# Five stages of a four-layer decoder in Bass: row strips for 64-wide heads, a bias folded into a matrix, and gates taken into the exponential

**Trace summary.** The page is one execution under the profiler, slowest core; times in us unless marked ns, Lnnn a source line. Parts: engine busy times, 40 slices in busy tenths (PEclk is TensorE's granted clock), DMA queues, the critical chain, the costliest instruction groups (busy, mean ns, idle before and its releaser), DMA issues. The chain is left out here.

```text
span 4997.1 us, 90315 instructions
## 1 busy us (share of the span) xinstructions
PE 3581.9 (72%) x28501; PEld 2648.4 (53%) x28501; DVE 3131.3 (63%) x5955; ACT 2404.7 (48%) x9569; POOL 2159.8 (43%) x2543
## 2 busy tenths in 40 slices
PE   7969677676679799971989223763999947369356
PEld 5646344465568577761656212563777723146356
DVE  6847588699957455557978622333666649878412
ACT  6959422344324477760469200221677722169235
POOL 3544288567634222221745054353232216545253
PEclk8979899888889899995989656886999969779578
DMA  6024100100000000000000510465000013120057
GB/s 82 2 38 57 31 1 1 42 1 1 1 11 2 21 4 4 4 2 3 3 13 10 92 40 29 138 191 163 1 0 0 0 43 105 44 42 2 13 196 253
DMA packets 365314, 210.42 MB, mean 42 GB/s; under 512 B 216339, under 2 KB 337452, under 8 KB 363668
## 3 DMA queue, kind: packets, MB, share of 16 engines
q1 hardware_dynamic: 351396, 180.67, 14.4%
q0 software_dynamic: 13568, 25.41, 1.5%
HBM read 156.40 MB, written 54.30 MB: 42 GB/s over the span
## 5 line engine op out<-in xcount | busy, mean ns | idle before, releaser
L2024 POOL TENSOR_TENSOR l1x_Sx<-l1x_Sx,l1x_sm 128x512 f32<-128x512 f32 x128 | 133.5, 1043 | 376.4 <-DVE l1x_sm L2167 376.4
L2024 POOL TENSOR_TENSOR l3a_Sx<-l3a_Sx,l3a_sm 128x512 f32<-128x512 f32 x128 | 133.5, 1043 | 353.5 <-DVE l3a_sm L2167 353.5
L2948 POOL DMA_INDIRECT l2f_results<-l2f_b_ys,l2f_b_xb x160 | 155.3, 971 | 217.3 <-DVE l2f_b_ys L2936 167.8
L1297 POOL TENSOR_TENSOR l0f_c_Z<-l0f_c_Z,l0f_c_shiftT 128x1024 f32<-128x1024 f32 x64 | 178.5, 2818 | 157.9 <-ACT l0f_c_shiftT L1219 157.9
L1175 PE MATMUL l0f_c_Y<-l0f_val,l0f_c_Z 128*128 128x128 f32 x1024 | 156.3, 325 | 113.7 <-DVE l0f_c_Z L1271 113.7
L1175 PEld LDWEIGHTS l0f_c_Y<-l0f_val,l0f_c_Z 128*128 128x128 f32 x1024 | 152.1, 240 | 120.2 <-DVE l0f_c_Z L1271 120.2
L2226 ACT ACTIVATE l3a_Sx<-l3a_Sx,l3a_nmx 128x128 f32<-128x128 f32 x512 | 199.2, 393 | 17.6 <-DVE l3a_nmx L2161 17.4
L2226 ACT ACTIVATE l1x_Sx<-l1x_Sx,l1x_nmx 128x128 f32<-128x128 f32 x512 | 200.1, 401 | 14.5 <-DVE l1x_nmx L2161 14.5
L1028 PE MATMUL l0f_acc<-l0f_d_xk,l0f_d_Z 128*128 128x128 f32 x1024 | 144.9, 285 | 82.9 <-POOL l0f_d_Z L995 82.6
L1028 PEld LDWEIGHTS l0f_acc<-l0f_d_xk,l0f_d_Z 128*128 128x128 f32 x1024 | 124.1, 191 | 149.5 <-POOL l0f_d_Z L995 148.8
L1098 ACT ACTIVATE l0f_d_Z<-l0f_d_Z 128x512 f32<-128x512 f32 x128 | 80.6, 630 | 242.2 <-POOL l0f_d_Z L990 242.2
(11 more groups left out here) (712 smaller groups left out, 12361.3 us busy)
## 6 DMA issues: line engine op xcount, KB each, us to landing
l3f_b_W<-in_l3f_we SPq DMA_DIRECT2D x72, 514.0 KB
l2f_b_W<-in_l2f_w SPq DMA_DIRECT2D x160, 192.0 KB
l3x_Mb<-l3x_dram_max SPq DMA_DIRECT2D x32, 512.0 KB, 3.4
l2f_sorted<-l2f_blank SPq DMA_DIRECT2D x1, 10400.0 KB, 58.6
l2f_b_xb<-l2f_sorted SPq DMA_DIRECT2D x40, 260.0 KB
l2f_o_y<-l2f_results SPq DMA_DIRECT2D x8, 1024.0 KB, 5.3
l3f_sorted<-l3f_blank SPq DMA_DIRECT2D x1, 4680.0 KB
l3f_b_xb<-l3f_sorted SPq DMA_DIRECT2D x18, 260.0 KB
```

Of the source, the lines that this page charges most:

```text
L1297: pool.tensor_tensor(piece(g, i), piece(g, i), bcast_mid(shiftT[:, g % 2, :], 4), ALU.subtract).then_inc(sub_done, 1)
L2024: pool.tensor_tensor(quad(Sx, s, q), quad(Sx, s, q), bcast_in(sm[:, s, 4 * q:4 * q + 4], P), ALU.mult).then_inc(w_done, 1)
L2948: pool.indirect_dma_start(Ys[:, :], bass.IndirectOffsetOnAxis(slot(j)[:, P:P + 1].bitcast(I32), 0), ys[:, j % 4, :], None, bounds_check=NB ...
```

**Old kernel.**

| | before |
|---|---|
| measured, median of 3 | 5007.74 us (5003.48 to 5016.55) |
| the profiled execution's own time, its span | 4999.0 us, 4997.1 us |
| busy: PE, DVE, ACT, POOL | 3581.9, 3131.3, 2404.7, 2159.8 us |
| dispatching softmax, start to end | 587 to 931 us |
| combining softmax | 958 to 1412 us |
| cross-attention of layer 1 | 1673 to 2229 us |
| causal attention of layer 3 | 3491 to 4024 us |
| gated attention, its second part | 4104 to 4314 us |

**Computes.**

```python
# L0 ffn: 64 experts x 32 slots = 2048 slots, on u = layernorm(x), phi_w (2048, 128)
logits = u @ phi_w.T + phi_b              # 32 batches x 128 tokens x 2048 slots
dispatch = softmax over the 32 slots of each expert      # mixes u into the slots
combine = softmax over the 64 experts, for each of the 32 slot numbers
# L1 xattn: 16 heads of 64, queries from u, keys and values from ctx, all with biases
# L3 attn: the same form, causal, keys and values from u, no biases
scores = einsum('bhqd,bhkd->bhqk', q, k) * scale
attn = softmax(scores, axis=-1)
out = einsum('bhqk,bhkd->bhqd', attn, v)
x = x + out.transpose(0, 2, 1, 3).reshape(B, S, H * dk) @ Wf.T + bf
# L3 xattn: 8 heads of 16, gates csum and itilde per head and token
Fmat = csum[..., :, None] - csum[..., None, :]
Dtilde = where(tril, Fmat, -inf) + itilde[..., None, :]
D = exp(Dtilde - max(Dtilde, axis=-1))
Ctilde = einsum('bhid,bhjd->bhij', qh, kh) * D / TAU
```

**Patch.** It does five things.

- Wide attention: the keys are stored densely, and each head's scores are a product of its own in one of two strips of 64 rows of TensorE, the two strips in turn into two banks of PSUM. A step has two halves in place of four quarters. The output product and the residual addition of batch b-2 are done in step b (before: of b-1). With biases, VectorE copies the queries with their bias in place of ScalarE, and the output bias is added to x by GpSimd in place of a product with a row of ones. The loop is entered after four steps in place of two.
- Slots, both stages: the bias phi_b goes into the matrix. The features of a layernormed token sum to zero, so the last row of phi is subtracted from all rows and replaced by the bias, and the last row of the turned tokens is one.
- Dispatching softmax: ScalarE copies three of four quarters of the logits out of PSUM (before: VectorE, with the bias). For the first quarter VectorE takes the maximum and subtracts it straight from PSUM.
- Combining softmax: one copy of 512 columns in place of two activations with bias; the maximum is taken pair by pair, one operand from PSUM; the inverse stays in PSUM, so that normalising reads one operand from there; all but the last sum moves from VectorE to GpSimd; products follow quarter by quarter.
- Gated attention: the mask is added to the gates by GpSimd before the exponential, and ScalarE takes exp(gate - value), one activation for each head; VectorE keeps only the weighting.

```diff
-def pipeline(eng, step):
+def pipeline(eng, step, lead=2):
...
-    step(1, 1, True, True, True)
-    with eng.Fori(0, PAIRS) as i:
-        step((i, 2), 0, True, True, True)
-        step((i, 3), 1, True, True, True)
+    for b in range(1, lead):
+        step(b, b % 2, True, True, True)
+    with eng.Fori(0, (NB - 2 - lead) // 2) as i:
+        step((i, lead), 0, True, True, True)
+        step((i, lead + 1), 1, True, True, True)
...
@@ -968,149 +971,181 @@
+                def subtract(b, q):
+                    wait(pool, max_done, 3 * b + q)
+                    part = by_expert(quarter(b, q))
+                    pool.tensor_tensor(part, part, bcast_in(mx[:, b % 2, q, :], PER), ALU.subtract).then_inc(sub_done, 1)
...
-                def add_max(b, s, q):
-                    wait(dve, tail_mm, count(b, 4, -4))
-                    wait(dve, l_mm, count(b, 4, q + 1))
-                    part = slice(q * 512, (q + 1) * 512)
-                    nc.vector.tensor_tensor(Z[:, s, part], L[q % 2][:, :], phi_b[:, part], ALU.add).then_inc(add_done, 1)
-                    wait(dve, add_done, count(b, 4, q + 1))
-                    nc.vector.tensor_reduce(mx[:, s, q, :], quarter(s, q), AXX, ALU.max).then_inc(max_done, 1)
...
+                def first_quarter(b):
+                    wait(dve, l_mm, 4 * b + 1)
+                    nc.vector.tensor_reduce(mx[:, b % 2, 0, :], by_expert(L[0][:, :]), AXX, ALU.max).then_inc(first_max, 1)
+                    wait(dve, first_max, b + 1)
+                    wait(dve, tail_mm, 4 * b - 7)
+                    nc.vector.tensor_tensor(by_expert(quarter(b, 0)), by_expert(L[0][:, :]),
+                                            bcast_in(mx[:, b % 2, 0, :], PER), ALU.subtract).then_inc(first_sub, 1)
+
+                def maxima(b, q):
+                    wait(dve, ev_done, 3 * b + q)
+                    nc.vector.tensor_reduce(mx[:, b % 2, q, :], by_expert(quarter(b, q)), AXX,
+                                            ALU.max).then_inc(max_done, 1)
...
+                def evict(b, q):
+                    wait(act, tail_mm, 4 * b - 7 + q)
+                    wait(act, l_mm, 4 * b + q + 1)
+                    nc.scalar.copy(quarter(b, q), L[q][:, :]).then_inc(ev_done, 1)
...
+            sp.dma_start(phiX[:, :], d["l0f_phiT"]).then_inc(phi_in, 16)
+            sp.dma_start(last[:, :], d["l0f_phiT"][P - 1:P].to_broadcast([P, SLOTS])).then_inc(phi_in, 16)
+            sp.wait_ge(minus_done, 1)
+            sp.dma_start(phiX[P - 1:P, :], d["l0f_phi_b"].rearrange("(a n) -> a n", a=1)).then_inc(row_in, 16)
+            sp.wait_ge(row_in, 16)
...
+            pool.memset(XT[:, :], 1.0)
...
+            dve.wait_ge(phi_in, 32)
+            nc.vector.tensor_tensor(phiX[:, :], phiX[:, :], last[:, :], ALU.subtract).then_inc(minus_done, 1)
...
@@ -1118,90 +1153,88 @@
-                    for c in (2 * q, 2 * q + 1):
-                        ins = nc.scalar.activation(Z[:, g % RING, c, :], L[q % 2][:, (c % 2) * TOK:(c % 2 + 1) * TOK],
-                                                   ACT.Identity, bias=phi_col[:, c:c + 1])
-                    ins.then_inc(ev_done, 1)
+                    nc.scalar.copy(pair(g, q), bank(g, q)).then_inc(ev_done, 1)
...
-                    nc.vector.tensor_tensor(top[:, 0:4, :], piece(g, 0), piece(g, 1), ALU.max).then_inc(max_steps, 1)
...
+                def pair_max(g, q):
+                    wait(dve, ev_done, 8 * g + q + 1)
+                    wait(dve, pair_done, 7 * g + q - 1)
+                    nc.vector.tensor_tensor(top[:, :, :], bank(g, q), pair(g, 0) if q == 1 else top[:, :, :],
+                                            ALU.max).then_inc(pair_done, 1)
...
-                    nc.vector.tensor_tensor(piece(g, i), piece(g, i), bcast_mid(inverse[:, :], 4),
+                    nc.vector.tensor_tensor(piece(g, i), piece(g, i), bcast_mid(QS[:, 0:TOK], 4),
...
+                    for q in range(1, 8):
+                        if g < GROUPS:
+                            pair_max(g, q)
+                        if 2 <= g < GROUPS + 2 and q <= 4:
+                            normalise(g - 2, q - 1)
...
+                def sums(g):
+                    for i in range(2):
+                        wait(pool, exp_done, 4 * g + 2 * i + 2)
+                        pool.tensor_tensor(add8[:, 4 * i:4 * i + 4, :], piece(g, 2 * i), piece(g, 2 * i + 1),
+                                           ALU.add).then_inc(sum_steps, 1)
+                    wait(pool, sum_steps, 3 * g + 2)
+                    pool.tensor_tensor(add4[:, :, :], add8[:, 0:4, :], add8[:, 4:8, :], ALU.add).then_inc(sum_steps, 1)
+                    wait(pool, sum_steps, 3 * g + 3)
+                    wait(pool, qs_mm, g)
+                    pool.tensor_tensor(add2[:, :, :], add4[:, 0:2, :], add4[:, 2:4, :], ALU.add).then_inc(sum_done, 1)
...
@@ -2024,55 +2036,65 @@
+                def bias(b):
+                    wait(pool, ln.done, count(b, 1, 1))
+                    pool.tensor_tensor(tile_of(X, b), tile_of(X, b), out_bias, ALU.add).then_inc(biased, 1)
...
-                def scores(b, s, q):
-                    wait(pe, add_done, count(b, 4, q - 1))
-                    for c in (2 * q, 2 * q + 1):
-                        mm = nc.tensor.matmul(S[q % 2][:, (c % 2) * 256:(c % 2) * 256 + 256], qT[:, s, c, :],
-                                              Kexp[:, s, c, :, :].rearrange("p h k -> p (h k)"), start=True, stop=True)
+                    nc.tensor.matmul(A[n][:, :], kv[:, s, :], wv[:, n * 512:(n + 1) * 512],
+                                     start=True, stop=True).then_inc(v_mm, 1)
+
+                def scores(b, s, o):
+                    wait(pe, add_done, count(b, 4, 2 * o))
+                    for i in range(4):
+                        for r in range(2):
+                            rows = slice(64 * r, 64 * r + 64)
+                            mm = nc.tensor.matmul(S[r][:, i * P:(i + 1) * P], qT[rows, s, 4 * o + i, :],
+                                                  kT[rows, s, 4 * o + i, :], start=True, stop=True)
                     mm.then_inc(s_mm, 1)
...
+                def sum_keys(b, s, o):
+                    wait(pe, num_done, count(b, 2, o - 1))
+                    wait(pe, pt_done, count(b, 4, 2 * o + 2))
+                    for h in range(8 * o, 8 * o + 8):
...
                 def project_out(b):
 
-                    wait(pe, xnt_done, min(b + 2, NB) if isinstance(b, int) else count(b, 1, 2))
+                    wait(pe, xnt_done, min(b + 4, NB) if isinstance(b, int) else count(b, 1, 4))
+                    wait(pe, x_done, count(b, 1, 0))
                     wait(pe, num_done, count(b, 2, 2))
-                    if out_bias is not None:
-                        nc.tensor.matmul(TO[:, 0:P], C.ones[0:1, :], out_bias, start=True, stop=False)
                     for c in range(8):
-                        mm = nc.tensor.matmul(TO[:, 0:P], oT[:, c, :], wf[:, c, :],
-                                              start=(c == 0 and out_bias is None), stop=(c == 7))
+                        mm = nc.tensor.matmul(TO[:, 0:P], oT[:, c, :], wf[:, c, :], start=(c == 0), stop=(c == 7))
                     mm.then_inc(y_mm, 1)
 
                 def step(b, s, tail, head, front):
                     prev, nxt = shift(b, -1), shift(b, 1)
...
-                def copy_keys(b, s):
-                    wait(dve, s_mm, count(b, 4, -4))
-                    if isinstance(b, int) and b == 0:
-                        dve.wait_ge(zeros_done, 1)
-                    for n in range(2):
-                        wait(dve, proj_mm, count(b, 6, 3 + n))
-                        for h in range(2):
-                            rows = slice(64 * h, 64 * h + 64)
-                            src = A[n][rows, :].rearrange("p (c k) -> p c k", c=4)
-                            dst = Kexp[rows, s, 4 * n:4 * n + 4, h, :]
-                            if k_bias is None:
-                                ins = nc.vector.tensor_copy(dst, src)
-                            else:
-                                ins = nc.vector.tensor_tensor(dst, src, bcast_in(k_bias[rows, 4 * n:4 * n + 4], P),
-                                                              ALU.add)
-                        ins.then_inc(k_done, 1)
-
-                def mask_max(b, s, q):
...
+                def copy_queries(b, s, n):
+                    wait(dve, s_mm, count(b, 2, -2))
+                    wait(dve, q_mm, count(b, 2, n + 1))
+                    nc.vector.scalar_tensor_tensor(qT[:, s, 4 * n:4 * n + 4, :], heads(A[n][:, :]), scale,
+                                                   bcast_in(q_bias[:, 4 * n:4 * n + 4], P),
+                                                   ALU.mult, ALU.add).then_inc(q_done, 1)
+
+                def copy_keys(b, s, n):
+                    wait(dve, s_mm, count(b, 2, -2))
+                    wait(dve, k_mm, count(b, 2, n + 1))
```

(124 more changed lines are left out.)

519 lines of the change are left out of this document (239 added, 280 removed).

**Forecast.** Five stages, 2097 us of the span, each had its own limit, mostly VectorE or PE. Terms of -110, -33, -75, -55 and -40 summed to -313 us: 4695 us, range 4610 to 4800 us, faster 0.97.

**Effect.** Faster: a run takes 6.4% less time than it did.

| | before | after |
|---|---|---|
| measured, median | 5005.61 us (5002.85 to 5016.55) | 4687.45 us (4686.47 to 4691.45) |
| ratio to before | | 0.9362, 95% interval 0.9346 to 0.9378 |
| span of the profiled execution | 4997.1 us | 4684.6 us |
| busy: PE, DVE, ACT, POOL | 3581.9, 3131.3, 2404.7, 2159.8 us | 3414.0, 2663.3, 2392.9, 2152.0 us |

A forecast was written before the change was run, and what follows sets the result against it.

The forecast's parts named there:

- Combining softmax, -110 predicted: Combining softmax: normalising with an operand in PSUM takes 1.2 us, PE becomes the limit, stage about 344 us: -110 us.
- 13 us of VectorE's work a group: Combining softmax: with an operand in PSUM, VectorE's work falls to about 13 us a group.
- 19 to 20 us a group: Combining softmax: expected time a group with PE as the limit (19 us a group), from about 27 us.
- Dispatching softmax, -33 predicted: Dispatching softmax: three quarters of VectorE's copies leave it, about 250 us remain, POOL about 260 us: -33 us.
- Scores in row strips, -50 us a stage predicted: Wide attentions: 64-row strips overlap, scores fall from 131.9 to about 80 us: -50 us a stage.
- the stall ahead of the output product: Wide attentions: this stall and the bias product go, about 25 us in the first and 5 us in the second.
- 75 and 55 us predicted: Wide attentions: total gains of the first and second, from cheaper scores, no bias product and no output-product stall.
- Gated attention, -40 predicted: Gated attention: VectorE's 184 us fall to a quarter, POOL's 123 and PE's 142 us remain, about 170 us: -40 us.
- The way to end slower: Whole kernel: no strip overlap, coarser halves +128 us, lower clock cancels the combining gain: 5060 us; slower given 0.02.

**Why the prediction was right, and where two of its terms were not.**

**The total.** 4695 us were predicted and 4687.45 us measured. The main cause is less work, and shorter work, on VectorE in the three stages that it had filled: its work fell from 384 to 212 us in the combining softmax, from 300 to 247 us in the dispatching one and from 184 to 44 us in the gated attention, and these stages won 112, 61 and 46 us, 219 of the 312 us. In the combining softmax the load alone does not explain it: with the group's maxima put back as they were, VectorE was busy only 261 of 414 us, and still the stage took 78 us more, with PE waiting 5.4 us a group for them in place of 1.3 us. The rest, 61 and 36 us, is PE's shorter work in the wide attentions. The errors of the terms had opposite signs (22 us too little for the dispatching softmax, 33 us too much for the attentions), so it is luck that the total is better than its parts.

**Combining softmax, -110 predicted, -112 measured.** The reason given was that VectorE and POOL hold each other up while VectorE reads two operands from SBUF, and that an operand in PSUM ends that. It does: all normalising now takes 1.21 us, and with the inverse put back into SBUF alone it took 2.77 us at the median, POOL's sums went from 2.36 to 3.34 us, and the stage took 44 us more. The Trainium skill, page "SBUF — State Buffer", section "Summary: rules for kernel authors", says that VectorE with two SBUF inputs and a GpSimd operation that reads SBUF exclude each other for a whole instruction. These durations agree: 1.21 us of its own and 2.36 us of POOL's make 3.57 us, and the longest normalising in that run took 3.45 us. But undone alone this gives back less than half of the gain. With the maxima alone put back behind the evictions, both operands in SBUF, the stage took 78 us more. The group's maximum stands in the ring (the circle of waits from engine to engine that each group goes through) from the last eviction over the shift to the next subtraction, and taking it pair by pair while the evictions still run leaves two short operations behind the last one: from there to the group's maximum it is 2.2 us at the median, and 6.7 us with the maxima put back. About 40 us of the 78 are the operations added there and about 27 us their lengthening beside POOL (an estimate from their shortest times), so the contention works in this part too, and the runs do not rank the two mechanisms. The prediction does not name the maxima: they can be only in its 13 us of VectorE's work a group, and their place in the ring is missing. That its 19 to 20 us a group came true (19.4 us, where the kernel before took 26.0 us) is in part luck: it took the limit that would be next, and the wait for the maxima, which it did not count, went as well. It named PE as that limit; it is POOL as much as PE, as the window of nine groups of the changed kernel shows (length, then busy us and instructions of PE, PEld, DVE, ACT and POOL, the clock, DMA):

```profile
1000.00:1180.00 180.00, 159.85 (x980) 140.84 (x979) 122.86 (x149) 84.21 (x130) 164.62 (x76) 0.94 0.00 1
```

POOL is busy 91% and PE 89% of it. The 44 and 78 us add up to 10 us more than the stage won. The two parts were not undone together, and the sums moved to POOL, the single copy for each bank and the products taken quarter by quarter were not undone at all; what they cost or gave stays open. The granted clock rose from 0.82 to 0.91 and PE's busy time fell from 302 to 282 us; with the inverse in SBUF the clock was 0.93 and the stage still 44 us longer, so the clock does not explain that part, but its share in the rest is not shown.

**Dispatching softmax, -33 predicted, -55 measured with its setup.** The mechanism, VectorE as the limit, was right: with the copies given back to VectorE it was busy 300 us again, and 39 of the 61 us went. The size was off: the stage with its setup was expected to fall by 33 us, to about 313, and takes 291 us. Waiting fell along with work: the stage ran 46.7 us longer than its busiest engine, VectorE, before, and 28.5 us longer than its busiest, now PE with 257 us, after. The prediction compared VectorE's 250 us and POOL's 260 us and did not name PE. The other 22 us of the 61 were not taken apart.

**Scores in row strips, -50 us a stage predicted, 57 us less in PE's scores measured.** That two strips run at once was read from products of 32 rows elsewhere in the kernel and holds for 64 rows. Products of the two strips in turn start within 0.01 us of each other; with the strips taken one after the other, PE's scores took 109.4 in place of 74.4 us and each attention 17 to 19 us more. The Trainium skill, page "TensorE: Matmul & The Clock Gate", section "Why this matters for your kernels", says that products in different row groups run concurrently and that a single one of 32 rows takes as long as one of 128. The records agree, here for 64 rows: a pair each 0.11 us in turn, one each 0.11 us within a strip, the distance of full-height products.

**Output product one step later.** This is the step that failed. The prediction took "the stall ahead of the output product" as part of what goes, 25 us in the first attention together with the bias product and 5 us in the second, and gave the new place no price. What there was to win it had nearly right: in the kernel before, the bias product took 14.9 us, and the output product's own waits were 8.7 us in each attention.

```profile
L2101 PE MATMUL l1x_TO<-l1x_bf,const_tile 1*128 1x128 f32 x64 | 14.9, 313 | 8.7 <-ACT l1x_oT L2238 8.7
L2103 PE MATMUL l3a_TO<-l3a_wf,l3a_oT 128*128 128x128 f32 x512 | 65.1, 280 | 8.7 <-ACT l3a_oT L2238 8.7
L2101 PEld LDWEIGHTS l1x_TO<-l1x_bf,const_tile 1*128 1x128 f32 x64 | 9.4, 183 | 33.5 <-issue 19.2 <-ACT l1x_oT L2238 14.3
```

The third row is that of the weight load, which runs ahead of the products. Its idle time, 33.5 us in all and about 1 us a step, is not time that the products waited. The expectation that putting the product back would cost 60 to 80 us took a stall of 1.2 us a step, and the move back cost nothing. The kernel before, layer 1, in the order of time (start, busy, then the idle time before in brackets):

```profile
1952.35 0.29 PEld L2101 LDWEIGHTS l1x_TO<-l1x_bf,const_tile 1*128 1x128 f32 x2 [1.08 <-issue]
1952.38 0.45 PE L2101 MATMUL l1x_TO<-l1x_bf,const_tile 1*128 1x128 f32 x2 [0.28 <-ACT l1x_oT L2238]
```

The load shows 1.08 us, the product 0.28 us. The new place brought a wait of its own, 27.4 us a stage for ScalarE's copy of the turned (transposed) tokens. With the product and the residual put back into the same step, and all else changed, the attentions took 478.4 and 479.0 us, which is 76.7 and 53.6 us less than before the change, against 75 and 55 us predicted, and the whole kernel took 4668.29 us, 19 us less than with the change. So the two terms fell short by the price of this one part, 16 and 18 us.

**Gated attention, -40 predicted, -46 measured.** VectorE's work fell to 44 us, a quarter as said. By the trace the ring behind it now sets the time. The waits from 3870 to 3990 us, about 24 steps, name its members (who waited for whom; us in total, times, longest):

```profile
DVE l3x_Ct L3439 <- PE l3x_S L3395: 84.1, 51, 4.2
ACT l3x_W L3453 <- POOL l3x_Mb L3380: 30.5, 19, 2.5
PE l3x_S L3395 <- POOL l3x_Q L3375: 19.0, 24, 1.8
```

POOL is the busiest there, 135 of 162 us. No run undid a part of this stage, so its cause is read from the trace and not shown.

**The way to end slower** asked for strips that do not overlap, for coarser halves that add 2 us to each attention step, and for a granted clock that falls under denser work. The strips overlap, a step of the attention of layer 3 fell from 16.2 to 15.0 us, and the clock of the combining softmax rose from 0.82 to 0.91.

**What to carry to other kernels.**

Ask of each operation not only how long it takes, but whether it stands behind the last event of its ring: here the maxima put back behind the last eviction cost 78 us while VectorE was busy only 63% of the stage. Ask also which engine an elementwise operation meets: one operand moved back to SBUF, beside POOL's work, cost 44 us. An operation moved to a later step is not free because its inputs are ready earlier: look for what the new place makes it wait for, and what it no longer fills; at the end of the step the product filled the time in which ScalarE caught up, and moving it forward cost 19 us. Read a stall from the row of the engine that works, not from that of its weight loads.

**What the runs showed of the hardware that was not expected.**

- Products in different row strips overlap without being issued in turn: strip by strip, a second row of starts begins at 3509.72, while the first goes on at 3509.82, 3509.93 and 3510.04. Its first record is 373 ns long, as the first of each half is, against 272 ns of the others; so it reads as the second strip's first instruction, started ahead of three that were issued before it (the records do not name the strip). The order in turn is still worth 0.55 us in each half (1.16 against 1.71 us).
- The contention of VectorE and POOL lengthens both in the profile: 1.21 to 2.77 us and 2.36 to 3.34 us at the median. A long duration of an elementwise operation can then be a sign of the neighbour, not of its own size.
- The mean granted clock of one stage, which goes to and fro between 2.4 and 1.2 GHz, moved with VectorE's work: in the combining softmax it was 0.82 before, 0.91 after, 0.83 with the maxima put back and 0.93 with the inverse in SBUF. PE's instructions were the same 1664 in the last three.
